# A graph layer's node stage: the chunk of one tile first, index tables and late weights behind the loads of x, two constants made by DVE

## What was changed

The chunk of one tile (106 rows) becomes chunk 0 instead of chunk 12, so that all offsets are shifted and the semaphore of the upper half of p, which the small chunk doesn't have, counts from the second chunk. The sync queue issues the loads of l2_w, mtn_w, rtm_w, dst and src after the last load of x instead of before the second and the fifth. The ones of the edge buffers and the bf16 copy of the identity are made by DVE at its start instead of by GpSimd.

```diff
@@ -38,10 +38,11 @@
 CT = 4
 CHUNK = CT * P
 FULL_CHUNKS = NODES // CHUNK
-LAST_ROWS = NODES - FULL_CHUNKS * CHUNK
+FIRST_ROWS = NODES - FULL_CHUNKS * CHUNK
 CHUNKS = FULL_CHUNKS + 1
 NODE_TILES = FULL_CHUNKS * CT + 1
-assert 0 < LAST_ROWS <= P
+
+assert 0 < FIRST_ROWS <= P
 
 
 X_RING = 4
@@ -1170,7 +1159,13 @@
                 eng.wait_ge(q_by_act, sum(n not in Q_ON_DVE for n in range(c + 1)))
 
         def chunk_size(c):
-            return (CT, P) if c < FULL_CHUNKS else (1, LAST_ROWS)
+            return (CT, P) if c > 0 else (1, FIRST_ROWS)
+
+        def first_row(c):
+            return 0 if c == 0 else FIRST_ROWS + (c - 1) * CHUNK
+
+        def rows_in(c):
+            return slice(first_row(c), first_row(c + 1))
 
         def over_steps(eng, step):
 
@@ -1182,18 +1177,16 @@
 
         def chunk_of(k, lag):
 
-            if not isinstance(k, int):
-                return k - lag, CT, P
             if not 0 <= k - lag < CHUNKS:
                 return None
-            return (k - lag, CT, P) if k - lag < FULL_CHUNKS else (k - lag, 1, LAST_ROWS)
+            return (k - lag, *chunk_size(k - lag))
 
         def reused(c):
 
             return not isinstance(c, int) or c >= 2
 
         def yc_of(c, t, rows):
-            return acc[:, c * CHUNK + t * P:c * CHUNK + t * P + rows]
+            return acc[:, first_row(c) + t * P:first_row(c) + t * P + rows]
 
         def nodes_tensor(pe, late_weights):
             def window_starts():
@@ -1239,7 +1232,7 @@
                     pe.wait_ge(yc_ready, 2 * c + 2)
 
                     pe.wait_ge(p_scaled, c + 1)
-                    pe.wait_ge(p_high_scaled, c + 1)
+                    pe.wait_ge(p_high_scaled, max(c, 2))
                     for t in range(tiles):
                         nc.tensor.matmul(pq_ps[0:rows, slot, t // 2, t, :], yc_of(c, t, rows), ab_t[:, 0:FEAT],
                                          start=True, stop=True)
@@ -1309,7 +1302,7 @@
 
                     if reused(c):
                         act.wait_ge(pq_ready, c - 1)
-                    nc.scalar.activation(acc[:, c * CHUNK:c * CHUNK + n], y_ps[:, 0:n], ACT.Identity,
+                    nc.scalar.activation(acc[:, rows_in(c)], y_ps[:, 0:n], ACT.Identity,
                                          bias=ntm_bc[:, 0:1]).then_inc(yc_ready, 1)
                     nc.scalar.activation(ysq_s[:, 1 - slot, 0:n], y_ps[:, 0:n], ACT.Square,
                                          bias=ntm_bc[:, 0:1]).then_inc(yc_ready, 1)
@@ -1458,7 +1451,7 @@
                         ins = nc.vector.tensor_scalar(q_s[0:rows, c % Q_SLOTS, t, :], pq_ps[0:rows, c % 2, 1, t, :],
                                                       r_all[0:rows, c + LAG_PQ, CT + t:CT + t + 1], None, ALU.mult)
                     ins.then_inc(q_by_dve, 1)
-                nc.vector.memset(acc[:, c * CHUNK:min((c + 1) * CHUNK, TABLE_ROWS)], 0.0).then_inc(acc_zero, 1)
+                nc.vector.memset(acc[:, first_row(c):first_row(c + 1) if c + 1 < CHUNKS else TABLE_ROWS], 0.0).then_inc(acc_zero, 1)
             dve.wait_ge(idx_mm, 2)
             nc.vector.tensor_copy(miss_i[:, :], miss_ps[:, 0:1]).then_inc(idx_done, 1)
 
@@ -1473,47 +1466,48 @@
                     if c >= X_RING:
                         sp.wait_ge(h_ready, c - X_RING + 1)
                     at = c % X_RING * CT
-                    if c < FULL_CHUNKS:
-                        sp.dma_start(x_s[:, at:at + CT, :],
-                                     x[c * CHUNK:(c + 1) * CHUNK, :].rearrange("(t p) h -> p t h", p=P))\
+                    if c > 0:
+                        sp.dma_start(x_s[:, at:at + CT, :], x[rows_in(c), :].rearrange("(t p) h -> p t h", p=P))\
                           .then_inc(x_in[c % X_RING], 16)
                     else:
-                        sp.dma_start(x_s[0:LAST_ROWS, at, :], x[c * CHUNK:NODES, :]).then_inc(x_in[c % X_RING], 16)
+                        sp.dma_start(x_s[0:FIRST_ROWS, at, :], x[rows_in(c), :]).then_inc(x_in[c % X_RING], 16)
                 sp.dma_start(src_v[:, :, :], src[VIRTUAL[0] // 2:VIRTUAL[-1] // 2 + 1:CADENCE, :, 0:GT]
                              .rearrange("a p t -> p a t")).then_inc(v_src_in, 16)
                 sp.dma_start(ntm_s[:, :], ntm_w).then_inc(w_in, 16)
                 load_x(0)
                 sp.dma_start(l1_s[:, :], l1_w).then_inc(w_in, 16)
-                sp.dma_start(l2_s[:, :], l2_w).then_inc(late_w_in, 16)
-                sp.dma_start(mtn_s[:, :, :], mtn_w.rearrange("(a p) f -> p a f", p=P)).then_inc(late_w_in, 16)
-
-                sp.wait_ge(masks, N_MASKS)
-                sp.dma_start(rtm_s[:, RBF_ROW:P], rtm_w).then_inc(late_w_in, 16)
                 for slot in range(2):
                     sp.sem_inc(p_out[slot], 16)
                 for c in range(1, X_RING):
                     load_x(c)
-                sp.dma_start(dst_i[:, :], dst).then_inc(idx_in, 16)
-                sp.dma_start(src_all[:, :].rearrange("p (a t) -> p a t", t=2 * GT), src.rearrange("a p t -> p a t"))\
-                  .then_inc(all_src_in, 16)
+
+                def load_late():
+                    sp.dma_start(dst_i[:, :], dst).then_inc(idx_in, 16)
+                    sp.dma_start(l2_s[:, :], l2_w).then_inc(late_w_in, 16)
+                    sp.dma_start(mtn_s[:, :, :], mtn_w.rearrange("(a p) f -> p a f", p=P)).then_inc(late_w_in, 16)
+                    sp.wait_ge(masks, N_MASKS)
+                    sp.dma_start(rtm_s[:, RBF_ROW:P], rtm_w).then_inc(late_w_in, 16)
+                    sp.dma_start(src_all[:, :].rearrange("p (a t) -> p a t", t=2 * GT), src.rearrange("a p t -> p a t"))\
+                      .then_inc(all_src_in, 16)
 
                 def store(table, staged, c, done):
                     tiles, rows = chunk_size(c)
-                    if c < FULL_CHUNKS:
-                        sp.dma_start(table[c * CHUNK:(c + 1) * CHUNK, :].rearrange("(t p) f -> p t f", p=P), staged)\
+                    if c > 0:
+                        sp.dma_start(table[rows_in(c), :].rearrange("(t p) f -> p t f", p=P), staged)\
                           .then_inc(done, 16)
                     else:
-                        sp.dma_start(table[c * CHUNK:NODES, :], staged[0:rows, 0, :]).then_inc(done, 16)
+                        sp.dma_start(table[rows_in(c), :], staged[0:rows, 0, :]).then_inc(done, 16)
 
                 def store_p(c):
                     sp.wait_ge(p_scaled, c + 3)
-                    if c < FULL_CHUNKS:
-                        sp.wait_ge(p_high_scaled, c + 3)
+                    if c > 0:
+                        sp.wait_ge(p_high_scaled, c + 2)
                     store(p_table, p_s[:, c % 2, :, :], c, p_out[c % 2])
                 for c in range(X_RING, CHUNKS):
                     load_x(c)
                     if c >= X_RING + 3:
                         store_p(c - X_RING - 3)
+                load_late()
                 for c in range(CHUNKS - X_RING - 3, CHUNKS):
                     store_p(c)
                 for c in range(CHUNKS):
@@ -1558,9 +1552,6 @@
                 then_const(nc.gpsimd.iota(unit_lim[:, :].rearrange("a (p h) -> a p h", h=2), [[UNIT, PAIRS], [0, 2]],
                                           base=-UNIT * (UNIT_LAG - 2), channel_multiplier=0,
                                           allow_small_or_imprecise_dtypes=True))
-                pool.wait_ge(eye_ready, 2)
-                then_const(nc.gpsimd.tensor_copy(ident_bf[:, :], ident[:, :]))
-                then_const(nc.gpsimd.memset(edge_t[:, :, :], 1.0))
 
                 pool.wait_ge(v_src_in, 16)
                 for k, g in enumerate(VIRTUAL):
@@ -1667,6 +1658,9 @@
                                                        1.0 / (RBF_ROW - WIN), None, ALU.mult))
 
                 nc.vector.memset(rs[:, :, 0, :], 1.0).then_inc(rs_set, 1)
+                nc.vector.memset(edge_t[:, :, :], 1.0).then_inc(consts, 1)
+                dve.wait_ge(eye_ready, 2)
+                nc.vector.tensor_copy(ident_bf[:, :], ident[:, :]).then_inc(consts, 1)
                 dve.wait_ge(rs_set, 1)
                 nodes_vector(dve, early_weights, late_weights)
```

More of the change, by code:

```diff
@@ L1107, in missed_passes_vector @@
                 results_again_vector(dve)
[L1109 to L1116, removed]
         def results_again_tensor(pe):
```

## What the kernel has to compute

```python
h = relu(layernorm(x))                                   # 6250 x 256
xf = layernorm(h @ ntm_w.T + ntm_b, norm_g, norm_b)      # 6250 x 128
i, j = src, dst                                          # 106250 edges, dst sorted
edge_attr = rbf @ rtm_w.T + rtm_b                        # 32 -> 128
cat = concatenate((xf[i], xf[j], edge_attr), axis=-1)    # 384
m = gelu(layernorm(cat @ l1_w.T + l1_b, ln_g, ln_b)) @ l2_w.T + l2_b
agg = segment_sum(m, j, num_segments=6250)
out = x + agg @ mtn_w.T
```

## The kernel as it stood

| What | Before |
|---|---|
| median of three runs | 1077.47 us |
| profiled execution: time, span | 1079.2 us, 1077.4 us |
| busy PE, DVE, ACT, POOL | 80%, 83%, 60%, 73% |
| chain that ended last: edge gathers on POOL, "issue" | 56%, 20% |
| gathers of x rows (64): first begins, last ends | 5.10 us, 85.03 us |
| load of the indices of the x gathers: issued, landing | 0.73 us, 2.7 us |
| DVE scales the last p chunk of 512 nodes, from | 82.22 us |
| loads of dst, src table: issue to landing | 12.2 us, 18.0 us |
| fifth load of x: issued; the longest landing of the x loads | 16.26 us; 11.1 us |
| loads of x (512 KB), stores of p (256 KB): median landing | 6.5 us, 3.9 us |

### One profiled run, no edit

One profiled execution on the slowest core, in us unless ns is written; L12 is line 12 of the kernel. 1 busy time (PEld: TensorE's weight loads), 2 busy tenths in 40 slices (PEclk: granted clock), 3 DMA queues, 4 the chain that ended last, 5 costly groups with the idle time before them and its releaser, 6 DMA issues.

```text
span 1077.4 us, 21423 instructions
## 1 busy us (share of the span) xinstructions
PE 865.7 (80%) x5667; PEld 794.1 (74%) x5667; DVE 894.3 (83%) x3360; ACT 651.2 (60%) x2573; POOL 789.0 (73%) x845
## 2 busy tenths in 40 slices
PE   4896798868888878888898888788888788777774
PEld 2675797767777778887787778688888677767663
DVE  5778688888988997998898899799889789868873
ACT  3884576556675667666667566666666646454441
POOL 7776777777777777777777777777777777777760
PEclk9998668787986896788778688878778866866765
DMA  9867323323333333333333333333333333332320
GB/s 233 260 193 209 85 79 86 83 83 84 89 84 86 88 89 85 87 88 87 86 88 87 83 90 90 84 84 89 90 85 89 86 86 88 87 86 80 83 73 21
DMA packets 85545, 105.36 MB, mean 98 GB/s; under 512 B 27044, under 2 KB 67640, under 8 KB 85416
## 3 DMA queue, kind: packets, MB, share of 16 engines
q0 software_dynamic: 27616, 58.71, 21.1%
q1 hardware_dynamic: 56696, 45.01, 14.2%
q10 hardware_dynamic: 1104, 0.18, 0.1%
HBM read 90.95 MB, written 12.88 MB: 96 GB/s over the span
## 4 chain that ended last, share of the span: by engine, by line
POOL 56%; issue 20%; DVE 11%; DMA 2%; PE 1%; ACT 1%; DVEq 1%; POOLq 0%; ACTq 0%
POOL gath L480 56%; DVE z L615 3%; DVE z L601 2%; DMA gath<-p_table,src_all 1%; PE agg_ps L918 1%; DVE z L550 1%; DVE nt L572 1%; DVE onehot L497 1%; DVE nt L570 1%; DVE nt L568 1%; ACT gel L768 0%; DVEq L504 0%; DVE nt L565 0%; DVE diag L521 0%; DMA p_table<-gel 0%
## 5 line engine op out<-in xcount | busy, mean ns | idle before, releaser
L480 POOL DMA_INDIRECT gath<-p_table,src_all x767 | 724.1, 944 | 236.7 <-issue 231.4
L918 PE MATMUL agg_ps<-onehot,gel 128*128 128x80 f32 x1664 | 258.5, 313 | 92.6 <-ACT gel L786 87.7
L918 PEld LDWEIGHTS agg_ps<-onehot,gel 128*128 128x128 f32 x1664 | 239.2, 223 | 119.1 <-issue 71.0
L768 ACT ACTIVATE gel<-z 128x128 f32<-128x128 f32 x832 | 244.8, 299 | 68.5 <-DVE z L550 53.7
L786 ACT ACTIVATE gel<-z 128x512 f32<-128x512 f32 x208 | 129.2, 628 | 239.2 <-DVE z L601 237.2
L911 PE MATMUL pre_ps<-win_q,edge_t 128*128 128x128 f32 x1664 | 254.1, 320 | 15.1 <-ACT edge_t L753 7.3
L911 PEld LDWEIGHTS pre_ps<-win_q,edge_t 128*128 128x128 f32 x1664 | 245.5, 235 | 18.7 <-ACT edge_t L753 9.8
L615 DVE SCALAR_TENSOR_TENSOR z<-z,nt,agg_ps 128x128 f32<-128x128 f32 x832 | 255.0, 341 | 2.1 <-issue 0.2
L550 DVE TENSOR_TENSOR z<-pre_ps,gath 128x512 f32<-128x512 f32 x192 | 125.3, 683 | 96.4 <-DMA gath<-p_table,src_all 86.9
L768 ACT ACTIVATION_READ_ACCUMULATOR gel<-z 128x1 f32 x832 | 158.7, 191 | 0.0
L601 DVE TENSOR_TENSOR z<-z,agg_ps 128x512 f32<-128x512 f32 x208 | 142.8, 687 | 3.7
(11 more groups left out here) (126 smaller groups left out, 942.5 us busy)
## 6 DMA issues: line engine op xcount, KB each, us to landing
edge_t<-in_rbf_t SPq DMA_DIRECT2D x104, 128.0 KB, 2.3
gath<-p_table,src_all POOLq DMA_INDIRECT x767
x_u<-in_x SPq DMA_DIRECT2D x51, 121.0 KB
out<-out_u SPq DMA_DIRECT2D x51, 121.0 KB
x_s<-in_x SPq DMA_DIRECT2D x12, 512.0 KB, 6.5
win_q<-q_table SPq DMA_DIRECT2D x104, 40.0 KB
p_table<-gel SPq DMA_DIRECT2D x12, 256.0 KB, 3.9
q_table<-x_s SPq DMA_DIRECT2D x12, 256.0 KB, 3.3
```

The costliest lines, as they stand in the source:

```text
L480: pool.indirect_dma_start(out=gath[:, par, h, t, :], out_offset=None, in_=p_table, in_offset=bass.IndirectOffsetOnAxis(ap=(src_all[:, g * ...
L768: ins = nc.scalar.activation(gel[:, h, t, :], z[:, par, h, t, :], ACT.Square, accum_out=ssum[:, par, 2 * h * GT + t:2 * h * GT + t + 1])
L918: return nc.tensor.matmul(win_ps[:, h, 0:WIN], gel[:, h, t, :], onehot[:, slot, t, :], start=start, stop=(t == GT - 1), skip_group_check=True)
```

## Forecast, written ahead of the run

GpSimd's 767 edge gathers set the end, moving with the first one's start. The last p store landing at 85.0 instead of 87.45 us starts it at 85.8, about 2.5 us earlier: 1075.0 us, range 1073.2 to 1077.5.

## Measured

Run time stayed within half a per cent, up by 0.29%.

The changed kernel is slower: 1081.65 us (median of 8 runs, 1079.62 to 1083.16) against 1077.57 us (8 runs, 1077.31 to 1079.33) for the kernel before beside it. The ratio is 1.0029 with a 95% interval of 1.0020 to 1.0039. Ratios here are the recorded ones, worked out from all runs of both kernels; they aren't the quotients of the medians (here 1.0038). The forecast was 1075.0 us.

The account below looks back on a forecast made before the run.

Parts of the forecast that it names:

- The frame: GpSimd's chain of 767 edge gathers of 944 ns sets the end; time moves one for one with the first gather's start.
- the strongest way to the other side: Sync queue: tables behind the last x load hold up p stores, scaling and DVE; 4 us lost give 1079.5; slower 0.06.
- The wait for x: Node stage: DVE's wait of 2.14 us for the fifth load of x, queued behind the tables, goes.
- the slow step after it: Node stage: the one step that was slow gives half a us more, last store landed at 85.0.
- The small chunk first: Node stage: first full chunk and filling steps gain about 1.5 us each, against one added step of about 4.65.
- an earlier first full chunk: Node stage: the first full chunk stands at the statistics of step 1 at about 11.3 instead of 12.77 us.
- a shorter fill: Node stage: the steps that fill the pipeline shorten by about 1.5 us.
- one more step of 4.65 us: Node stage: twelve full chunks from step 1 on instead of eleven add one step of about 4.65 us.
- The rest of the sum: Drain after the last statistics at 62.5: 18.9 + 0.7 us more gives the last store at 82.1.
- GpSimd's own part: GpSimd before the edge gathers: without the 1.79 us memset and a cast, x gathers end near 83.8 instead of 85.03.
- The constants on DVE: Memset of 1.79 us and a short cast leave GpSimd, taken as 1.2 us earlier for its x gathers.
- starting point: First edge gather at 88.22 us in the trace of before, from which its start about 2.5 us earlier was reckoned.

## Looking back

### Why the prediction was wrong

**The frame held.** The prediction said that the chain of 767 edge gathers on GpSimd sets the end, and that the time moves with the start of the first one. In all eight traces (the two kernels and six experiments) the chain runs for 956.4 to 958.3 us from the first gather's start to the last one's, and 32.3 to 32.8 us follow. Little but the first gather's start, and up to 1.9 us in the pace of the gathers, is left to differ. The prediction also had the chain never wait for its consumers; it does a little, 2.1 us in seven gathers, alike in the kernel before and the changed one.

**The main cause, and the step that failed.** The prediction named as the strongest way to the other side that the tables, moved behind the last load of x, would hold up the stores of p in the same queue, so that the scaling two chunks on would wait for its buffer. It gave slower 0.06, and its sum had no term for it. This is what happened. The src table goes out as 52 x 128 = 6656 runs of 64 bytes. With its load at 57.43 us, the issue of the p store behind it lasted 7.85 us instead of 0.37, and DVE waited 3.14 us and ScalarE 3.27 us for that store. With that one load put back in front of the fifth load of x, and dst and the weights left late, the ratio to the kernel before was 1.0001 instead of 1.0029; with it as late as in the change but in ScalarE's queue, 0.9997. Neither interval reaches that of the changed kernel. So 3.0 to 3.4 us of the 1077.6 hang on where this one load stands. Moving the late loads alone, with nothing else of the change, gave 1.0024. With two buffers and a step of 4.65 us a store has about 9 us before its buffer is wanted again, and the wait for this one ended 11.8 us after its issue began (59.00 to 70.83).

The trace of before had shown the same thing in the issue of the fifth load of x, the first transfer behind the tables, for which DVE waited until 28.63:

```profile
16.26 6.32 SPq L1477 DMA_DIRECT2D x_s<-in_x  x1
```

The prediction took from it the wait of 2.14 us, but not the held issue of 6.32 us that made it, and so moved the cause to a place where something else stands behind it.

That a queue is served in order is also what the Trainium skill says, on the page "DMA: Bandwidth & Descriptors", section "Queues, rings and completion order": descriptors of one row are consumed in ring order on each DMA engine, and an engine alternates between rows. The trace agrees: with the table in ScalarE's row, the store took 0.38 us to issue and nothing waited for it.

That the load holds the queue because it is in small pieces was not tried by itself. What speaks for it is dst, of the same 416 KB but in 128 rows: the load of l2_w right behind it was issued in 0.51 us.

**The wait for x.** The prediction booked 2.14 us for it and half a us for the slow step after it. In the traces it is worth more: with the late loads alone, the statistics of the fifth chunk came at 26.96 instead of 28.63 us, and those of the last chunk of 512 nodes at 59.89 instead of 63.03, which is 3.1 us. The step is slow because the wait leaves TensorE idle:

```profile
31.42 2.92 PE L1221 MATMUL agg_ps<-z,ntm_t 128*128 128x512 f32 x4 [2.16 <-DVE z L1415]
```

In the kernel before, the granted clock is then 0.54 from 33 to 36 us and the transposes there take 1.83 instead of 1.04 us; the step lasts 6.40 us where 4.65 is usual. With all loads put back into the changed kernel, a wait of 3.39 us was followed by a clock of 0.50 over 6 us and a step of 8.23 us. The Trainium skill, on the page "TensorE: Matmul & The Clock Gate", Part 1, says that the slower clock is the default and that activity releases the faster one; these drops, each behind 2.16 to 2.84 us of idleness, agree with it. But idleness of this length doesn't always bring a drop: in the trace of the changed kernel TensorE was idle for 2.50 us behind the wait for the store, and the clock stayed at 1.00. Against the trace this term was too small; against the median, from which the prediction subtracted it, it was too large, as the part on trace and median below shows.

**The small chunk first.** The prediction took 1.5 us for an earlier first full chunk and 1.5 us for a shorter fill, against one more step of 4.65 us, so that for the order alone the last statistics would come 1.65 us later. The small last step that falls away (2.2 us in the trace of before, from the scaling at 82.22 to the last store at 84.46) about makes that good: by its own sum the order gained nothing. The last statistics came 3.3 us later: with the table out of the way in both, at 63.00 us with the small chunk first and at 59.70 us with it last. Of the 3.0 us only 1.35 were there. The statistics of step 1 came later, at 13.20 instead of 12.77 us, not at 11.3: l1_w lands 6.2 instead of 5.3 us after its issue, and TensorE's first matmul, which waits for it and for which DVE's early weights wait, starts at 8.61 instead of 7.80 us. Why l1_w lands later is not settled: the loads of x follow it sooner in the queue, but with only the late loads moved it took 5.6 us. The rest of the sum held: from the last statistics to the last store it took 19.6 us, and 19.7 were measured. The last store was issued at 82.66 us with the small chunk first and at 81.19 us with it last, and the ratios were 0.9997 and 0.9988. So the traces show a cost: 0.65 us at the first gather, where GpSimd's own part already cuts the benefit short; the ratios don't settle it. With the tables back in front of x the small chunk first was worse, 1.0025.

**The constants on DVE.** The prediction gave them 1.2 us on GpSimd and let the node stage decide. The x gathers end 1.4 us earlier, and alone they change nothing: 1.0001. They could matter only where the x gathers set the first gather, as in the kernel with the table in ScalarE's queue and the small chunk last; that kernel was not run without them.

**From trace to median.** The prediction subtracted its gain from the median, but took its starting point (first gather at 88.22 us) from an execution of 1079.2 us, 1.6 us over the median. With the table in ScalarE's queue and the small chunk last, the first gather came 2.94 us earlier than in the trace of before and the profiled time was 2.8 us shorter, but the median only 1.1 us (1076.59 against 1077.68; ratio 0.9988). So 1.7 us of what the traces show didn't reach the median, where the forecast took over the whole of its 2.5 us. Why the executions of before differ by this much stays open: in the 19 beside that kernel none lies between 1077.8 and 1079.0 us, and 11 lie below and 8 above. One candidate is the clock: the slow step of the trace costs 1.75 us, about the size of the gap, and the same length of idleness came with and without a drop. The pace of the gathers differs by as much (1.5 to 1.9 us), but the traces of before and of the constants alone, both over 1079 us, have the quicker pace. No execution of before under 1078 us was profiled, so neither was tested.

**The sum of it.** By the ratios, the forecast was 0.9977 and the result 1.0029. Of the 0.0052 between them (5.6 us), 0.0032 is the table's load in the sync queue, 0.0009 the order of the chunks, and 0.0011 what even the kernel without both lacked to the forecast. Each of these is uncertain by about 0.001.

### What to carry to other kernels

Before a load is moved "out of the way", look at the issue time of what stands behind it in its queue: where a transfer takes 6 us to issue instead of 0.4, look at the load ahead of it (here 6656 pieces of 64 bytes); wherever that load is put, its new neighbour inherits the delay. Put it in a queue with nothing urgent behind it, or before transfers that have slack. A short wait that leaves TensorE idle for 2 to 3 us can cost about as much again through the clock (1.75 us behind a wait of 2.14, 3.6 us behind one of 3.39), though it didn't each time. When the last store is what the next stage waits for, a small remainder chunk kept last gives a short last step and a small last store. And a gain read from one trace is subtracted from the time of that execution, not from the median.

### What the runs showed of the hardware that was not expected

- A held issue. The sync queue's issue of a 256 KB store lasted 7.85 us right behind a load of 6656 runs of 64 bytes, and 0.37 us otherwise; the table's own issue took 0.44 us. The cost shows up on the next instruction of the queue, not on the load that makes it. How long it lasts follows the table: in the six traces with the table in the sync queue the transfer behind it was held for 6.32 to 12.97 us, and each time the hold ended 2 to 4 us before the table landed (66.85 against 69.9 us in the changed kernel).
- The same load in another queue, at the same time, took about as long (13.7 against 12.5 us) and delayed nobody: transfers of the two queues went on side by side.
- TensorE at 1.2 GHz after short idleness. Idle times of 2.84 us and 2.27 us were followed by a granted clock of 0.50; the same four matmuls then took 3.78 and 2.68 instead of 1.96 us. It is not a matter of the idle time alone: after 2.50 us of it in the changed kernel the clock stayed at 1.00, and with the table in ScalarE's queue the clock was 0.50 from 81 to 84 us with TensorE busy all the while (six matmuls of 128 columns took 1.49 us, and 0.83 us in the kernel with the small chunk last, where the clock was 1.00). The latter came behind the last product of p and held up no gather.
- The gathers have two paces. The last one starts 956.4 to 956.7 us after the first in six of the eight traces, and 958.2 and 958.3 us after it in the other two (e.g. 724.0 against 725.5 us of busy time for the 767). What sets the pace was not found.
